# The delta rule in groups of four steps: the small triangular system solved for all groups ahead of the recurrence

## What was changed

Before: `w` starts as -alpha k and `u` as beta v only in the recurrence, which multiplies the state by k, scales, and then applies the triangle (three pairs of operations a group). After: in the preparation, for every group, W (from -alpha k) and U (from beta v) are solved by substitution with the products k.k, six operations a chunk on VectorE. The recurrence takes u = U + M W, without the triangle. The spread therefore carries three arrays, W, q and k: twelve fills a block, through a ring of six banks, six before the sum of an older block and six after it. Columns are permuted to (step in group, group, sequence), so projections read their tokens far apart and later readers read runs. VectorE now forms the products with q too; GpSimd has no part. The corrections take half the columns and no zeros, and are done after the third operation of the block's last group. The constants lose a part that nothing used. The diff, cut to its core:

```diff
-C_ID, C_HM, C_MS, C_MT, C_ONES, C_SAME, C_COL, C_HMT, C_SEL, C_END = 0, 128, 144, 272, 400, 528, 656, 672, 800, 800 + E * P
...
-            qT = xnT
-            tri = sbt("tri", [P, B, T // SUB, SUB - 1, SUB - 1])
-            hq = sbt("hq", [P, NP, TOK // SUB])
+            NC = TOK // NB
+            kq = sbt("kq", [P, NC, 2, SUB, NQ])
+            wu = sbt("wu", [P, NC, 2, SUB, NQ])
+            xv = xnT[:, :].rearrange("p (b n t) -> p t n b", b=B, t=SUB)
+            GN = NQ // B
...
+                        def project(out, w, c):
+                            return pe.matmul(bank[out][:, :], wT[:, w, :], xv[:, :, c * GN:(c + 1) * GN, :], start=True,
+                                             stop=True)
...
-                            pe.matmul(bank[c % 2][:, :], wT[:, 1, :], xnT[:, c * NB:(c + 1) * NB], start=True,
-                                      stop=True).then_inc(k_full, 1)
+                            project(c % 2, 1, c).then_inc(k_full, 1)
...
+                        def start_w(c):
+                            act.wait_ge(k_ready, c + 1)
+                            act.activation(flat(wu[:, c, 0]), flat(kq[:, c, 0]), ACT.Identity,
+                                           scale=rates[:, 0:1]).then_inc(w_ready, 1)
...
-                        def lower(c):
...
-                            g, cc = gk[:, c % 2], ct[:, c % 2]
-                            dve.wait_ge(g_ready, c + 1)
-                            v.step(dve.tensor_tensor(cc, g[:, 3:5, :], g[:, 0:1, :].broadcast_to((P, 2, NQ)), ALU.mult))
-                            v.step(dve.tensor_tensor(g[:, 1:3, :], g[:, 1:3, :], cc, ALU.add))
-                            v.step(dve.tensor_tensor(cc, g[:, 1:4:2, :], g[:, 5:6, :].broadcast_to((P, 2, NQ)), ALU.mult))
-                            dve.tensor_tensor(g[:, 2:5:2, :], g[:, 2:5:2, :], cc, ALU.add).then_inc(tri_ready, 1)
...
+                                last = dve.tensor_tensor(
+                                    prod[:, c % 2, :, lo:hi, :], kq[:, c, :, st + 1:SUB, :],
+                                    kq[:, c, 0:1, st:st + 1, :].broadcast_to((P, 2, hi - lo, NQ)), ALU.mult)
+                            last.then_inc(prod_ready, 1)
...
+                        def solve(c):
+                            g = gk[:, c % 2]
+                            after(dve, solved, c)
+                            dve.wait_ge(g_ready, c + 1)
+                            dve.wait_ge(w_ready, c + 1)
+                            dve.wait_ge(u_ready, c + 1)
+                            for st, (lo, hi) in enumerate(ST):
+                                v.step(dve.tensor_tensor(
+                                    part[:, :, 0:hi - lo, :], g[:, lo:hi, :].unsqueeze(1).broadcast_to((P, 2, hi - lo, NQ)),
+                                    wu[:, c, :, st:st + 1, :].broadcast_to((P, 2, hi - lo, NQ)), ALU.mult))
+                                add = dve.tensor_tensor(wu[:, c, :, st + 1:SUB, :], wu[:, c, :, st + 1:SUB, :],
+                                                        part[:, :, 0:hi - lo, :], ALU.add)
+                                if st < SUB - 2:
+                                    v.step(add)
+                                else:
+                                    add.then_inc(solved, 1)
...
-                                lower(c - 3)
...
-                            k4, q4 = steps_of(kn, c), steps_of(qT, c)
-                            pool.wait_ge(k_ready, c + 1)
-                            pool.wait_ge(q_ready, c + 1)
-                            for st, (lo, hi) in enumerate(ST):
-                                last = pool.tensor_tensor(prod[:, c % 2, 1, lo:hi, :], q4[:, st + 1:SUB, :],
-                                                          k4[:, st:st + 1, :].broadcast_to((P, hi - lo, NQ)), ALU.mult)
-                            last.then_inc(pq_ready, 1)
+                                solve(c - 3)
...
+            XQ, XW, XK = range(3)
+            kwq = sbt("kwq", [P, 2, 3, SUB, NS, B, DH])
+            mkq = sbt("mkq", [P, 2, (NS + 1) * SUB, B, DH])
+            ub = sbt("ub", [P, 2, SUB, NS, B])
...
-            pair = sbt("pair", [P, 2, HB, 2, DH])
+            dot = sbt("dot", [P, 2, SUB, HB])
+            outer = sbt("outer", [P, 2, SUB, HB, DH])
+            pair = sbt("pair", [P, 2, 2, HB, DH])
             near = sbt("near", [P, 2, HB, DH])
...
+            corr = sbt("corr", [P, 2, NP, HC])
...
+            FILLS, EARLY = 12, 6
+            RING = (0, 1, 2, 3, 5, 6)
+            SOURCE = ((wu, 0), (kq, 1), (kq, 0))
+            PLACE = (XW, XQ, XK)
...
+            def half(a, c, k):
+                return a[:, bass.ds(c, 1), :, k * HC:(k + 1) * HC].rearrange("p a t m -> p (a t) m")
...
+                    def spread(n, c, k, fills):
+                        for m in fills:
+                            if not known(n, 0) or m >= EARLY:
+                                pe.wait_ge(spread_in, n * FILLS + (m - EARLY + 1))
+                            source, x = SOURCE[m // 4]
+                            rows = half(source[:, :, x], c, k)
                             for j in range(2):
-                                last = pe.matmul(bank[m % 4][:, j * NBT:(j + 1) * NBT], sel[:, 2 * (m % 4) + j, :],
-                                                 rows, start=True, stop=True)
+                                last = pe.matmul(bank[RING[m % EARLY]][:, j * NBT:(j + 1) * NBT],
+                                                 sel[:, 2 * (m % 4) + j, :], rows, start=True, stop=True)
                             last.then_inc(r_full, 1)
...
                         pe.wait_ge(corr_ready, n + 1)
+                        if not known(n, 0):
+                            pe.wait_ge(ys_read, n)
...
+                            pe.matmul(bank[4][:, 0:NBT], ident, rows[:, e], start=(e == 0), stop=False,
+                                      skip_group_check=True)
+                        for st, (lo, hi) in enumerate(ST):
+                            last = pe.matmul(bank[4][:, (st + 1) * HC:NBT], ident,
+                                             corr[:, par, lo:hi, :].rearrange("p k m -> p (k m)"), start=False,
+                                             stop=(st == SUB - 2), skip_group_check=True)
                         last.then_inc(ys_full, 1)
...
+                    def phase(i, k):
+                        n = i * 2 + k
+                        spread(i * 2 + (k + 2), i + 1, k, early)
+                        sum_y(n, k)
+                        spread(i * 2 + (k + 2), i + 1, k, late)
...
+                    def evacuate(n, k, fills, later):
+                        for m in fills:
+                            if later and m == 0:
+                                act.wait_ge(corr_ready, n - 1)
+                            if later and m == 8:
+                                act.wait_ge(blk_done, n - 1)
+                            act.wait_ge(r_full, n * FILLS + (m + 1))
+                            to = kwq[:, k, PLACE[m // 4]].rearrange("p t n b e -> p (t n b) e")
                             e = 2 * (m % 4)
...
+                            act.activation(to[:, :, e:e + 2].rearrange("p n e -> p e n"),
+                                           bank[RING[m % EARLY]][:, :].rearrange("p (e n) -> p e n", e=2),
+                                           ACT.Identity).then_inc(spread_in, 1)
...
+                    def corrections(c, par, k):
+                        h = half(hq, c, k)
+                        u = ub[:, par].rearrange("p t n b -> p t (n b)")
...
+                            last = dve.tensor_tensor(corr[:, par, lo:hi, :], h[:, lo:hi, :],
+                                                     u[:, st:st + 1, :].broadcast_to((P, hi - lo, HC)), ALU.mult)
...
+                    def steps(n, c, par):
+                        first, last = known(n, 0), known(n, NBLK - 1)
+                        u0 = half(wu[:, :, 1], c, par).rearrange("p t (n b) -> p t n b", n=NS)
+                        dve.wait_ge(spread_in, n * FILLS + 8)
+                        if not known(n, 0, 1):
+                            dve.wait_ge(ys_full, n - 1)
...
                                         ins = dve.tensor_tensor(
-                                            mkq[:, bs, slot:slot + 2].rearrange("p b w t e -> p b (w t) e"),
-                                            now.unsqueeze(2).broadcast_to((P, HB, 2 * SUB, DH)),
-                                            kq[:, par, bs, k].rearrange("p b w t e -> p b (w t) e"), ALU.mult)
+                                            mkq[:, par, k * SUB:(k + 2) * SUB, bs, :],
+                                            now.unsqueeze(1).broadcast_to((P, 2 * SUB, HB, DH)),
+                                            kwq[:, par, XQ:XW + 1, :, k, bs, :].rearrange("p x t b e -> p (x t) b e"),
+                                            ALU.mult)
                                     elif op == 1:
```

(140 more changed lines are left out.)

151 lines of the change are left out of this document (35 added, 116 removed).

## The computation

```python
k = k / max(norm(k), 1e-12)
alpha, beta = 0.5 * sigmoid(alpha_raw), 0.5 * sigmoid(beta_raw)   # one per head
# for each sequence and head, M is 8 x 8, for each step t:
yt = M @ qt
M  = M - alpha * outer(M @ kt, kt) + beta * outer(vt, kt)
y  = concat_heads(yt) @ Wproj.T
```

## Where the time went without the edit

| | before |
|---|---|
| time, median of three (lowest to highest) | 1555.39 us (1551.43 to 1555.79) |
| profiled execution: time, span | 1550.2 us, 1548.4 us |
| TensorE, VectorE, ScalarE, GpSimd busy | 1218.7, 1161.7, 831.8, 166.5 us |
| recurrence: first fill to the last store of y | 982.9 to 1341.3 us, the store 0.38 us |
| 1100 to 1200 us: TensorE, VectorE, ScalarE busy | 84.95, 91.91, 42.05 us |
| granted TensorE clock, 1100 to 1200 us | 0.95 |
| 895 to 990 us: TensorE, VectorE, ScalarE, GpSimd busy | 69.22, 64.83, 59.97, 47.87 us |

### Its profile

How to read it: one execution, slowest core, us unless ns; L and a number is a source line. 1 busy time by engine, 2 the same in 40 slices (tenths; PEclk the granted TensorE clock), 3 DMA queues, 4 the chain that set the end, 5 groups by cost and what they waited for, 6 DMA issues and landing times. The chain is left out here.

```text
span 1548.4 us, 24488 instructions
## 1 busy us (share of the span) xinstructions
PE 1218.7 (79%) x6747; PEld 851.8 (55%) x6747; DVE 1161.7 (75%) x3195; ACT 831.8 (54%) x1477; POOL 166.5 (11%) x279
## 2 busy tenths in 40 slices
PE   3888888888775999999999887678898887614586
PEld 2455555555463777778777643445455554402465
DVE  6666666666468677777777768598989998696997
ACT  3555555555443988889888766643344442013232
POOL 0000000000013000000000055100000000001562
PEclk9999999999755999999999989879999998855887
DMA  5000000000000211111111000000000000000000
GB/s 189 2 1 0 0 0 0 0 0 0 1 1 3 63 48 41 47 46 43 44 45 44 25 1 1 1 1 0 0 0 0 0 0 0 0 15 0 7 20 27
DMA packets 21850, 27.61 MB, mean 18 GB/s; under 512 B 1665, under 2 KB 11378, under 8 KB 21810
## 3 DMA queue, kind: packets, MB, share of 16 engines
q1 hardware_dynamic: 21810, 27.13, 5.6%
HBM read 24.90 MB, written 2.23 MB: 18 GB/s over the span
## 5 line engine op out<-in xcount | busy, mean ns | idle before, releaser
L1078 DVE TENSOR_TENSOR ffn_hl<-ffnw_w1n,ffn_hh 128x512 fp32r<-128x512 f32 x256 | 172.0, 690 | 96.0 <-ACT ffn_hh L1060 90.6
L604 ACT ACTIVATE att_prob<-bank 128x384 f32<-128x384 f32 x256 | 111.6, 488 | 169.2 <-PE bank L430 169.2
L1054 ACT ACTIVATE ffnw_w1n<-bank,ffn_b1T 128x512 f32<-128x512 f32 x256 | 176.5, 689 | 27.7 <-PE bank L1020 17.0
L679 DVE TENSOR_REDUCE att_mx<-bank 128x3 f32<-128x384 f32 x256 | 130.2, 552 | 70.7 <-PE bank L416 70.7
L1060 ACT ACTIVATE ffn_hh<-ffnw_w1n 128x512 fp32r<-128x512 f32 x256 | 162.0, 633 | 8.1
L1455 PE MATMUL bank<-delta_mkq,const 128*128 128x256 f32 x256 | 121.1, 641 | 13.2 <-DVE delta_corr L1537 13.2
L1502 ACT ACTIVATE delta_kq<-bank 128x512 f32<-128x512 f32 x128 | 119.0, 1061 | 5.7 <-PE bank L1447 5.5
L1447 PE MATMUL bank<-xnT,delta_sel 128*128 (+1 forms) x256 | 74.1, 454 | 53.0 <-ACT delta_kq L1502 53.0
L1568 DVE TENSOR_TENSOR delta_mkq<-delta_state,delta_kq 128x512 f32<-128x512 f32 x128 | 82.5, 686 | 38.9 <-PE bank L1458 27.2
L1018 PE MATMUL bank<-ffn_xh,ffn_w1h 128*128 (+1 forms) x256 | 101.6, 397 | 2.3 <-DVE ffnw_w2n L1119 2.3
L1028 PE MATMUL bank<-ffn_hh,ffn_w2h 128*128 128x512 f32 x256 | 101.3, 396 | 0.7 <-DVE ffn_hl L1078 0.7
(11 more groups left out here) (249 smaller groups left out, 2831.6 us busy)
## 6 DMA issues: line engine op xcount, KB each, us to landing
ffnw_w2n<-gates SPq DMA_DIRECT2D x64, 256.0 KB, 3.1
x<-in_L_attn_x SPq DMA_DIRECT2D x4, 512.0 KB, 5.9
ffnw_w2n<-in_L_ffn_w SPq DMA_DIRECT2D x1, 2048.0 KB
out_x<-x SPq DMA_DIRECT2D x8, 256.0 KB, 2.2
const<-in_const SPq DMA_DIRECT2D x1, 912.0 KB
fp_wdn<-in_L_ffn_w_down SPq DMA_DIRECT2D x1, 176.0 KB, 3.0
gates<-ffn_gT SPq DMA_DIRECT2D x8, 16.0 KB
fp_wgn<-in_L_ffn_w_gate SPq DMA_DIRECT2D x2, 64.0 KB, 1.8
```

The lines of the kernel that those rows point to most:

```text
L604: act.activation(prob[:, g % 2, r, :], bank[A_BANK + r][:, 0:3 * P], ACT.Exp).then_inc(p_ready, 1)
L679: dve.tensor_reduce(mx[:, :, g * R + r], bank[A_BANK + r][:, 0:3 * P].rearrange("p (k j) -> p k j", k=3), AX.X, ALU.max).then_inc(max_done, 1)
L1054: act.activation(hid[:, n % 4, :], bank[n % 4][:, :], ACT.Gelu_apprx_tanh, bias=b1T[:, n:n + 1]).then_inc(hid_ready, 1)
L1078: dve.tensor_tensor(hl[:, n % 4, :], hid[:, n % 4, :], hh[:, n % 4, :].bitcast(F32), ALU.subtract).then_inc(hl_ready, 1)
```

## On the chip

New time over old: 0.9698, so faster.

The kernel takes 1505.88 us (median of four, 1500.85 to 1506.22) where it took 1553.41 us (median of four): a ratio of 0.9698, 95% interval 0.9675 to 0.9721, so 47.5 us less. The profiled execution has a span of 1499.1 us, 49.3 us shorter than that of before.

A forecast was written before the change was run, and what follows sets the result against it. TensorE was to become the recurrence's pace at 19.1 us a block, taking it from 359 to 311 us (48 us off). With preparation 4 us more and constants 2 us less: about 1510 us, range 1484 to 1534 us.

The forecast's parts named there:

- under a microsecond of waiting a block: Recurrence before: VectorE sets the pace, 20.2 us a block and 4.6 us a group, with under a microsecond of waiting.
- VectorE's saving, put at about 65 us: Recurrence: 64 groups would give back about 65 us were VectorE still the pace, a block falling to 16.0 us.
- The size of that pace: Recurrence after: TensorE needs 19.1 us a block for fills, sum and corrections, and becomes the pace.
- Twelve fills: TensorE's fills in each block of the recurrence: four more than before, twelve costing 10.9 us.
- sum and corrections: TensorE in each block: the sum over products stays at 7.55 us, corrections with half the columns take 0.7 us.
- The recurrence: Whole recurrence stage: 311 us where it was 359 us, 48 us off.
- the first two blocks' fills: Start of the recurrence: these fills take 22 us before the regular turns.
- the fourteen turns of TensorE: Middle of the recurrence: 14 blocks at TensorE's pace of 19.1 us, 268 us.
- the rest: End of the recurrence: the last block's groups and sum, about 21 us.
- The preparation: Stage before the recurrence: 4 us more, with larger substitution, projections perhaps at half rate, GpSimd's products and ScalarE's stores gone.
- The smaller load of constants: Loading of constants: 2 us less.
- The feared turn: Recurrence fills fall to 0.47 us a record from 0.23; block 31 us, kernel near 1695 us; chance of slower 0.07.

## Afterwards

### Why the prediction was right

The main cause of the measured outcome: a block of the recurrence costs 18.0 us instead of 21.2 us on average, because three holds on VectorE went and one new one came. What went is, first, the work of three pairs of operations in every group (3.2 us a block, about 50 us in all). Second, the wait of each block's last group for TensorE's sum of the block before, which came behind a whole spread of fills: 0.8 us a block where TensorE runs at full speed. Third, TensorE's slower clock in some blocks, which made that wait longer; all these waits came to 27.2 us. What came is TensorE's own work, twelve fills a block for eight, which leaves it no free microsecond and sets the new pace.

No one part gives the gain alone. The kernel before without those operations gained 16.5 us, since the waits for the sum grew from 27.2 to 59.7 us; the kernel after with operations of the same shapes put back was still 20.2 us faster than before; both together gave 47.5 us. As ratios these are 1.25, 1.37 and 3.02%, so the parts add up to the whole within their intervals, and that they help each other beyond their sum is not shown. Keeping TensorE's clock up in the kernel before, by matmuls that nobody reads, gained 12 to 16 us. That the gain ends where it does is TensorE's doing: leaving half of its sum out gave 23 to 25 us more (1480.4 us), leaving out 17 us of VectorE's work gave nothing (1506.4 us).

The wait for the sum went by more than the order. Before, the product of a block's last group waited for the sum of the block before, because in every second block it writes a part of the room that this sum reads; and the corrections had one room for all blocks. After, two blocks in turn have rooms of their own, and a block waits only for the sum of two blocks before; the trace shows no wait of VectorE for a sum. No run separates the rooms from the new order of fills and sum.

Point by point:

- The forecast read the kernel before as paced by VectorE, with under a microsecond of waiting a block. That holds for a calm block only in part: with 3.2 us of VectorE's work left out, a block at full clock fell by just 0.8 us, from 20.3 to 19.5 us, as the wait for the sum took over. The forecast didn't rest on it, since it took the new time from TensorE.
- That VectorE's saving, put at about 65 us, would not be had in full, since TensorE becomes the pace, is what happened, and it carried the forecast of 1510 us. The 65 us are not the saving of 64 groups: at 4.6 us less 3.75 us these give 54 us, and only with the block's wait and cheaper corrections does it come to 16 x (20.2 - 16.0) = 67 us. The trace after shows TensorE busy for 100 of 100 us and VectorE waiting 2.2 us a block for fills.
- The size of that pace was 19.1 us a block and is 18.5 us. The term is too large because the length of a merged row was taken for its rate. Sixteen records of fills in 3.63 us are fifteen intervals and the last record's own 0.38 us: 0.217 us a record, not 0.227. The sum's row of 7.55 us likewise stands for 7.36 us of pace. Twelve fills cost 10.4 us (10.9 forecast), sum and corrections 8.1 us (8.25 forecast).
- The recurrence was put at 311 us and took 305.3 us. By the forecast's own terms: the first two blocks' fills took 23.3 us (22 forecast; their first sixteen records took 6.20 us for the usual 3.62 us), the fourteen turns of TensorE 259.2 us (268 forecast), the rest 22.8 us (21 forecast).
- The preparation was put at 4 us more and took 7.2 us more. That projections would read tokens far apart at half rate was right: the interval of a record of 512 columns rose from 0.43 to 0.87 us, read from timelines of the two kernels, and TensorE's busy time in the stage from 60.8 to 76.1 us. Not counted was the end: from VectorE's last product to the first fill it takes 13.3 us where it took 8.8 us, because the last three substitutions run one after the other on VectorE, from 975.5 to 988.5 us; TensorE is busy for 2.8 us of that time and ScalarE for 2.3 us. So the end makes some 4.4 us of the 7.2 us and the part before it 2.7 us. No run tests this.
- The smaller load of constants was put at 2 us and gave about 1 us (first VectorE operation at 4.92 us for 5.97 us).
- Part of the closeness is luck: the recurrence came out 5.7 us below its forecast and the preparation 3.2 us above, and the 1.7 us less after the recurrence were in no term and have no known cause.
- The feared turn, fills at the rate of the sum's reads, did not come: they read runs of 64 elements and keep 0.217 us a record.
- What the prediction didn't see in the kernel before is TensorE's clock. It read a calm block of 20.2 us; the average is 21.2 us, because in some blocks, after a pause of about 3.2 us, the granted clock is 0.85 on average (a part at the lower of its two levels, 1.2 GHz, where the longest record takes 767 ns for the usual 379 ns, the rest at 2.4 GHz), half a spread takes 6.48 us for 3.69 us, and VectorE waits up to 3.6 us for the sum instead of 0.82 us. Five matmuls a block that nobody reads, put into the pause, took 15.7 us off the kernel before on the medians (8 to 17 us by the interval of the ratio). The same pause stands in the calm blocks, and why only some fall is open. After the change TensorE has no pause within the recurrence until its last sum, and from 1000 to 1270 us its clock stays at 1.00. The forecast was not hurt, because it was made with full-speed rows for a TensorE that would not pause.

The Trainium skill, "TensorE: Matmul & The Clock Gate", section "Part 1: The HAM clock gate", says that "the default state is throttled, and activity releases the throttle". By that rule matmuls put into the pause should keep the clock up, and the run with them agrees: clock from 0.95 to 1.00 in the same 100 us, and the time less by 8 to 17 us.

### What to carry to other kernels

Before an operation is taken off the pace-setting engine, draw the cycle of the other engines around it: which wait stands next in the loop, which room in memory it guards, and what is the next engine's full work in one turn. A rate is read from the starts of the records, not from the length of a merged row. If TensorE pauses in each turn of a loop that waits for its result, look at the granted clock of single turns; matmuls that nobody reads, put into the pause, took 12 to 16 us off the kernel before here.

### What the hardware showed unexpectedly

Order in memory costs on whichever side doesn't run along it. TensorE's sum read elements 8 apart at 0.46 us a record of 256 columns, and runs of 16 at 0.22 us in a run of the kernel after with its products stored channel by channel. That run was 28 us slower than the kernel after all the same, since VectorE paid: its product of 512 elements took 0.69 us written in runs and 1.04 us written 16 apart, and its reduction of 256 elements 0.41 us read in runs and 0.57 us read 16 apart. The Trainium skill, "SBUF — State Buffer", section "Door 1: The DMA port swizzle", says that accesses which keep crossing to a new 16-byte line pay a penalty; all of these agree, with steps of 32 bytes and 64 bytes at 2.1, 1.5 and 1.4 times the time.

GpSimd working beside VectorE seems to have been dear in the preparation before. One addition of 256 elements on VectorE, the same line of the kernel, took 1.73 us in three chunks while GpSimd formed its products and 0.42 to 0.43 us in the other five, when GpSimd's products were done; yet the product just ahead of it took 0.41 us with GpSimd at work too. VectorE's product of keys, 256 elements, fell from 1.52 us on average to 0.42 us after, but that product also read keys 16 bytes apart before and in runs after, so it is no measure of GpSimd alone. In all VectorE was busy there for 61.5 us before and 59.4 us after, though it took over GpSimd's work and a larger solution. No run here isolates this.
